# Regrouping the fp8 rounding of eight batches: one, three and four in place of one, one, three and three

## Chip, cores and metric

One NeuronCore of a Trainium2 chip runs the whole program. The metric is the device time of one execution in microseconds (us). The profile is one execution, recorded by the hardware profiler; its span runs from the first to the last instruction.

## The reference, cut to what matters

The input is `x` of shape (8, 256, 128), so eight batches of 256 tokens. Two layers follow each other, and each sub-layer is added to its input and normalised over the last axis:

```python
x = layernorm(x + L0_attn(x))   # gated linear attention, 8 heads, state scanned over the tokens
x = layernorm(x + L0_ffn(x))    # fp8 linear layer, below
x = layernorm(x + L1_attn(x))   # 16 heads; q, k, v are spike counts of 4 steps of a leaky neuron, then softmax
x = layernorm(x + L1_ffn(x))    # 2 shared experts and the best 2 of 16 routed ones, SiLU gated

def quant_fp8(x):               # L0_ffn: one scale for the WHOLE tensor
    amax = max(abs(x))
    scale = min(448 / max(amax, 1e-12), 448)
    return clip(x * scale, -448, 448).astype(float8_e4m3fn), 1 / scale

x_fp8, x_scale = quant_fp8(x2d); w_fp8, w_scale = quant_fp8(weight)
out = bfloat16(x_fp8 @ w_fp8.T * (x_scale * w_scale) + bias)
```

The spike count of a constant current over four steps is a count of fixed thresholds that the current exceeds; the kernel computes it so.

## The kernel before

There are two phases. The first loops over the eight batches with the gated linear attention. It leaves each batch's normalised tokens in `xa` (128 partitions, two chunks of 128 tokens a batch, 128 features) and its largest absolute value in `amax`. The scale of the fp8 rounding needs the maximum over all eight batches, so no batch can be rounded before the first phase is over. The second phase is a software pipeline of steps i = -1 to 9. In step i four parts of different batches stand beside each other, and `parts(i)` says which of them exist:

- ahead, batch i+1: fp8 linear layer, its layer norm (`arA`), q, k and v projections, thresholds (`over`, `spikes_qk`, `spikes_v`);
- core, batch i: attention scores, exponentials, sums of values;
- behind, batch i-1: output of the attention, layer norm, router;
- experts, batch i-2: up projections, gates, down projection, layer norm, store.

So step -1 has only ahead, step 0 ahead and core, step 1 ahead, core and behind, and from step 2 on all four run. Each engine has a program of its own, written by hand in a fixed order, and the engines meet at semaphores. An instruction that waits holds back everything behind it on its engine.

The fp8 rounding is done by VectorE in `quant(n, b0, b1)`, for batches b0 to b1-1 at once: five instructions of `quantize` (L921 to L925), each waiting for the one before, with the two temporaries in halves of `gT`, a tile of the first phase. The last one writes bf16 tokens into `q8` and raises the semaphore `q8_sb` by one. Batch 0 is rounded before the steps (`quant(0, 0, 1)`), batch 1 at the end of step -1, batches 2 to 4 in step 0 behind `ffn_end` and in front of the first threshold `over(0, 0, 2)`, and batches 5 to 7 in step 0 behind `spikes_v`.

What uses them, in step i: TensorE waits for `q8_sb` (L514) and for `vv_sb`, transposes the two chunks of batch i+1 (L521), ScalarE copies the result to `q8T` (L748), TensorE multiplies it by the weight (L529), VectorE scales it in `take_ffn` (L1078, tile `fb`) and goes on to the layer norm, whose result is `arA` (L995, written in `ffn_end`). TensorE transposes `arA` (L575), ScalarE copies it (L767), TensorE projects q and k (L582), ScalarE adds the bias (L775, tile `cur`), and VectorE starts on the thresholds (L1098) when `qk_sb` says that `cur` is there. `turn` (L1123, tile `tq`) is VectorE's transpose of the value sums; it frees `bank[4]`, for which TensorE's `values` (L486) waits. GpSimd computes the inverse deviations (L819, L820) and adds a bias to `xa` (L887).

Of the kernel before, what the change touches and what calls it, by code (L numbers as in the profile page):

```python
# [13 lines left out]
B, S, D = 8, 256, 128  # L14
# [77 lines left out]
def fused_layers(nc, a, out):  # L92
# [3 lines left out]
    with ExitStack() as ctx:  # L96
# [3 lines left out]
        def sem(name):  # L100
            return ctx.enter_context(nc.semaphore(name))
# [88 lines left out]
        q8_sb = sem("q8_sb"); q8T_ps = sem("q8T_ps"); q8T_sb = sem("q8T_sb"); f_ps = sem("f_ps"); f_rd = sem("f_rd")  # L190
# [95 lines left out]
        def _(pe):  # L286
# [204 lines left out]
            def step(i, par):  # L491
# [19 lines left out]
                if experts:  # L511
                    up(0)
                if ahead:
                    pe.wait_ge(q8_sb, i + 2 if isinstance(i, int) and i <= 1 else 4)  # L514
                    if not (isinstance(i, int) and i < 0):
                        pe.wait_ge(vv_sb, aa)
                    if behind and not (isinstance(i, int) and i < 2):
                        pe.wait_ge(lg_rd, cc)
                    bt = bank[5][:, 0:P].bitcast(BF16)
                    for c in range(C):  # L520
                        ins = nc.tensor.transpose(bt[:, c * P:(c + 1) * P],  # L521
                                                  q8[:, bass.ds(aa * 2 + c, 1), :].rearrange("p a d -> p (a d)"), identb[:])
                    ins.then_inc(q8T_ps, 1)
# [99 lines left out]
                if experts:  # L623
# [9 lines left out]
                    ins.then_inc(dn_ps, 1)  # L633

            steps(pe, step)


# [276 lines left out]
        def _(dve):  # L914
            V = nc.vector

            def quantize(ch, src, scale, y, m, dst):

                ch(V.tensor_scalar(y, src, scale, FP8_MAX, ALU.mult, ALU.min))  # L921
                ch(V.tensor_scalar(m.bitcast(U32), y.bitcast(U32), 0x7F800000, None, ALU.bitwise_and))
                ch(V.tensor_scalar(m, m, 2.0 ** -6, 1.5 * 2.0 ** 20, ALU.max, ALU.mult))
                ch(V.scalar_tensor_tensor(y, y, -FP8_MAX, m, ALU.max, ALU.add))
                return V.tensor_tensor(dst, y, m, ALU.subtract)  # L925
# [65 lines left out]
            def scaled(r, mvb, rs_, rs_ready, index, to):  # L991

                dve.wait_ge(rs_ready, index + 1)
                for c in range(C):
                    ins = V.tensor_scalar(to(c), r[:, c:c + 1, :], mvb[:, c, 0:1], rs_[:, 1, c:c + 1], ALU.subtract, ALU.mult)  # L995
                return ins
# [70 lines left out]
            def quant(n, b0, b1):  # L1067

                y, m = (gT[:, k].rearrange("p h t -> p (h t)")[:, 0:(b1 - b0) * S].rearrange("p (c d) -> p c d", d=D)
                        for k in range(2))  # L1070
                ch = Chain(dve, k_q, n, 4)
                quantize(ch, xa[:, b0 * C:b1 * C, :], sx[:, 2:3], y, m, q8[:, b0 * C:b1 * C, :]).then_inc(q8_sb, 1)
                ch.end()
# [7 lines left out]
            def ffn_end(aa):  # L1081

                if not (isinstance(aa, int) and aa < 1):
                    dve.wait_ge(x2T_ps, aa)
                    dve.wait_ge(xo_sb, aa)
                scaled(qy, amv, ars, ars_sb, aa, lambda c: arA[:, c:c + 1, :]).then_inc(x2_sb, 1)
# [38 lines left out]
            def attention_sum(cc):  # L1125

                dve.wait_ge(w_ps, cc + 1)
                dve.wait_ge(xo_sb, cc + 1)
                V.tensor_tensor(cr[:], bank[5][:, 0:S].rearrange("p (c d) -> p c d", c=C), xa[:, bass.ds(cc * 2, 2), :], ALU.add)\
                    .then_inc(w_rd, 1)  # L1130

            def project_b(cc, par):
                scaled(cr, cmv, crs, crs_sb, cc, lambda c: crA[:, par, c:c + 1, :]).then_inc(x3_sb, 1)
# [75 lines left out]
            def step(i, par):  # L1209
# [41 lines left out]
                    hidden(mm, 1, up_bank(i, 1))  # L1251
                if ahead:
                    ffn_end(aa)
                if behind:
                    attention_sum(cc)
                if experts:
# [7 lines left out]
                if behind:  # L1264
# [1 line left out]
                    variances(cmv, cbn, cmv_sb)  # L1266
                    rest.end()
                    project_b(cc, 1 - par)
                if isinstance(i, int) and i == 0:
                    quant(2, 2, 5)  # L1270
                if core and (behind or not ahead):
                    turn(i, 0)
                if ahead:
# [34 lines left out]
                    spikes_v(aa, 1 - par)  # L1308
                    lif.end()
                if isinstance(i, int) and i == 0:  # L1310
                    quant(3, 5, B)
                if behind:
                    route = Chain(dve, k_top, cc, 6)
                    route_begin(cc)
# [37 lines left out]
                if behind:  # L1352
                    route.meet()
                    route.link(route_norm())
                    route.end()
                if isinstance(i, int) and i < 0:
                    quant(1, 1, 2)
                if isinstance(mm, int) and mm == B - 1:

                    dve.wait_ge(yo_free, mm + 1)  # L1360
# [4 lines left out]
            one.meet()  # L1365
            one(V.tensor_tensor(scl[:], sx[:, 3:4], sw[:, 3:4], ALU.mult))
            steps(dve, step)


# [46 lines left out]
```

## Time and profile before

| quantity | value |
|---|---|
| median of the runs shown | 349.98 us |
| lowest and highest of the three | 341.47 and 350.32 us |
| the profiled execution itself | 341.61 us |
| its span, first to last instruction | 339.8 us |
| TensorE matmul busy in the span | 276.9 us (81%) |
| VectorE busy in the span | 209.9 us (62%) |
| ScalarE busy in the span | 182.1 us (54%) |
| GpSimd busy in the span | 112.5 us (33%) |

The profiled execution is 1.81 us longer than its span, and 8.37 us shorter than the median. Shares of busy time are averages over stages with different limits; the steps around the change fill some 45 us in the middle of the span.

### The profile page before, as it was taken

Reading aid. Unit: us, or ns where it says so; the run is one execution under the profiler, and the core shown is the slowest. Engines: PE = TensorE matmul, PEld = TensorE weight load, DVE = VectorE, ACT = ScalarE, POOL = GpSimd, SP = SyncE. Lnnn points to the kernel's source line nnn. Section 1 sums busy time; section 2 is a strip of 40 time slices with the busy share of each in tenths; the row PEclk is TensorE's granted clock in tenths of the full one; section 3 lists DMA queues with packets and bytes.
Section 4 is the critical chain, followed back from the end, with each engine's and each line's share of the span. In section 5 each row is a group of like instructions: output and inputs, shape, how many; then the busy total and the mean of one; then the engine's idle time right before and its main releaser. Section 6 shows DMA issues by size and latency. Waiting matters only on the chain.

```text
span 339.8 us, 6901 instructions
## 1 busy us (share of the span) xinstructions
PE 276.9 (81%) x2220; PEld 179.3 (53%) x2220; DVE 209.9 (62%) x678; ACT 182.1 (54%) x391; POOL 112.5 (33%) x183
## 2 busy tenths in 40 slices
PE   0987999999999999314558789999999999989583
PEld 0963657667565675202133345656465565658462
DVE  3136553543425444464698787979798887967663
ACT  1357444354453445001675687778868877772330
POOL 2001350624516151101111124453726454444441
PEclk9999999999999999955597999999999999999698
DMA  8800000000000000000000000000000000000001
GB/s 259 280 0 2 0 18 1 17 16 0 15 0 15 15 0 0 2 0 0 0 1 2 0 3 3 0 17 1 15 0 15 0 18 2 1 17 16 3 0 31
DMA packets 8391, 6.70 MB, mean 20 GB/s; under 512 B 769, under 2 KB 7681, under 8 KB 8369
## 3 DMA queue, kind: packets, MB, share of 16 engines
q1 hardware_dynamic: 7648, 5.04, 4.8%
q10 hardware_dynamic: 720, 1.38, 1.3%
q8 instruction: 12, 0.20, 0.2%
q14 instruction: 11, 0.08, 0.1%
HBM read 5.37 MB, written 1.05 MB: 19 GB/s over the span
## 4 chain that ended last, share of the span: by engine, by line
PE 51%; DVE 24%; issue 8%; POOL 7%; ACT 5%; DMA 2%; DVEq 1%; POOLq 0%; ACTq 0%; SPq 0%
PE bank L387 9%; PE bank L410 8%; PE bank L631 6%; PE bank L499 5%; DVE n L1099 3%; PE bank L360 3%; PE bank L343 3%; PE bank L438 2%; PE bank L398 2%; PE bank L486 2%; DMA gT<-x_dram 2%; DVE pp L1044 2%; PE bank L401 2%; ACT ee L721 2%; DVE tq L1123 1%
## 5 line engine op out<-in xcount | busy, mean ns | idle before, releaser
L721 ACT ACTIVATE ee<-bank 128x512 f32<-128x512 f32 x128 | 66.9, 604 | 7.4 <-PE bank L463 7.2
L499 PE MATMUL bank<-x3T,wup 128*128 128x256 f32 x160 | 42.4, 395 | 0.4 <-ACT cB L737 0.4
L486 PE MATMUL bank<-ee,va 128*32 128x256 f32 x512 | 37.1, 410 | 4.2 <-DVE tq L1123 4.1
L865 POOL TENSOR_TENSOR hc<-hb,cB 128x256 f32<-128x256 f32 x28 | 22.0, 786 | 35.0 <-DVE hb L1186 22.9
L499 PEld LDWEIGHTS bank<-x3T,wup 128*128 128x128 f32 x160 | 27.7, 190 | 9.1 <-issue 5.8
L387 PE MATMUL bank<-xT,amat 128*128 128x256 f32 x128 | 30.7, 391 | 1.5 <-ACT vs L679 1.5
L682 ACT ACTIVATE gT<-bank 128x512 f32<-128x512 f32 x32 | 19.1, 597 | 22.2 <-PE bank L387 22.2
L1044 DVE TENSOR_TENSOR pp<-bank,dd 128x512 f32<-128x512 f32 x32 | 20.6, 686 | 16.7 <-PE bank L410 16.7
L410 PE MATMUL bank<-gT,xT 128*128 128x512 f32 x64 | 30.2, 594 | 0.4 <-DVE fromT L979 0.4
L828 POOL TENSOR_TENSOR toT<-lpT,cst 32x1024 bf16<-32x1024 f32 (+1 forms) x14 | 26.2, 1892 | 1.6 <-issue 1.0
L733 ACT ACTIVATE th<-bank 128x256 f32<-128x256 f32 x40 | 15.3, 386 | 21.3 <-PE bank L499 21.1
L387 PEld LDWEIGHTS bank<-xT,amat 128*128 128x128 f32 x128 | 22.4, 189 | 7.9 <-ACT vs L679 1.9
L819 POOL TENSOR_SCALAR rstd<-mv 128x2 f32<-128x2 f32 x8 | 1.8, 225 | 68.2 <-DVE mv L988 68.2
L486 PEld LDWEIGHTS bank<-ee,va 128*32 128x32 f32 x512 | 14.5, 114 | 18.1 <-issue 7.0
L1023 DVE TENSOR_TENSOR rs<-bank,xs 128x256 f32<-128x256 f32 x8 | 3.4, 425 | 30.2 <-PE bank L360 30.2
L690 ACT ACTIVATE dd<-bank 128x512 f32<-128x512 f32 x32 | 17.4, 595 | 6.7 <-PE bank L401 6.7
L1099 DVE SCALAR_TENSOR_TENSOR n<-cur,n 128x512 bf16<-128x512 f32 (+1 forms) x32 | 19.7, 616 | 0.4
L631 PE MATMUL bank<-wdn,hc 128*128 128x128 f32 x128 | 18.3, 289 | 0.0
L463 PE MATMUL bank<-qn,km 32*128 32x256 bf16 x256 | 15.1, 293 | 3.7 <-ACT km L793 3.4
L1180 DVE SCALAR_TENSOR_TENSOR ha<-th,bank 128x256 f32<-128x256 f32 x40 | 16.2, 406 | 2.5 <-ACT th L733 2.5
L631 PEld LDWEIGHTS bank<-wdn,hc 128*128 128x128 f32 x128 | 17.0, 206 | 0.0
L995 DVE TENSOR_SCALAR crA<-cr,cmv,crs 128x128 f32<-128x128 f32 x16 | 8.0, 540 | 14.5 <-POOL crs L820 14.5
(193 smaller groups left out, 542.6 us busy)
## 6 DMA issues: line engine op xcount, KB each, us to landing
gT<-x_dram SPq DMA_DIRECT2D x2, 512.0 KB, 8.2
xs<-x_dram SPq DMA_DIRECT2D x8, 128.0 KB, 2.1
out_dram<-yo SPq DMA_DIRECT2D x8, 128.0 KB, 1.8
wup<-wup_dram SPq DMA_DIRECT2D x1, 640.0 KB, 5.4
wqT<-wqT_dram ACTq DMA_DIRECT2D x1, 512.0 KB, 4.5
wkT<-wkT_dram ACTq DMA_DIRECT2D x1, 512.0 KB, 5.5
wdn<-wdn_dram SPq DMA_DIRECT2D x1, 320.0 KB, 5.7
wqkvo<-wqkvo_dram SPq DMA_DIRECT2D x1, 256.0 KB, 4.8
```

Source lines behind the costliest of these rows:

```text
L387: ins = nc.tensor.matmul(bank[5 - r % 2][:, k * S:(k + 1) * S], amat[:, 2 * r + k, :], xT[:, par, :], start=True, stop=True)
L410: ins = nc.tensor.matmul(bank[k][:, :], xT[:, par, c * P:(c + 1) * P], gT[:, par, 4 * k:4 * k + 4, c * P:(c + 1) * P], start=True, stop=True)
L486: ins = nc.tensor.matmul(bank[4][32 * q:32 * q + 32, (g % 2) * S:(g % 2 + 1) * S], va[:, par, c, 4 * q + g, :], ee[:, g % 2, q, c, :], sta ...
L499: ins = nc.tensor.matmul(bank[bk][:, n * S:(n + 1) * S], wup[:, k, n, :], x3T[:, par, :], start=True, stop=True)
L631: ins = nc.tensor.matmul(bank[6][:, c * P:(c + 1) * P], src[:, k, c * P:(c + 1) * P], wdn[:, k, :], start=(k == 0), stop=(k == NBLK - 1))
L682: nc.scalar.activation(gT[:, par, 2 * r:2 * r + 2, :], bank[5 - r % 2][:, :].rearrange("p (h t) -> p h t", h=2), ACT.Copy).then_inc(g_sb, 1)
L690: ins = nc.scalar.activation(dd[:, c, 4 * k:4 * k + 4, :], bank[2 + k][:, :].rearrange("p (h t) -> p h t", h=4), ACT.Exp)
L721: ins = nc.scalar.activation(ee[:, g % 2, q], bank[q][:, :].rearrange("p (c t) -> p c t", c=C), ACT.Exp, scale=1.0 / (STEPS * STEPS * floa ...
L828: nc.gpsimd.tensor_tensor(toT[32:64, c], lpT[32:64, bass.ds(b * 2 + c, 1), :].rearrange("p a t -> p (a t)") .unsqueeze(1).to_broadcast([32 ...
L865: nc.gpsimd.tensor_tensor(hc[:, k], hb[:, k], cB[:, k - 1], ALU.mult).then_inc(hc_sb, 1)
L1044: ins = V.tensor_tensor(pp[:, c, 4 * k:4 * k + 4, :], bank[k][:, :].rearrange("p (h t) -> p h t", h=4), dd[:, c, 4 * k:4 * k + 4, :], ALU. ...
L1099: return V.scalar_tensor_tensor(to[:, lo:hi], cur[:, lo:hi], thr[n], before[:, lo:hi], ALU.is_gt, ALU.add)
```

## The change

The rounding of batches 1, 2 and 3 becomes one group, placed in step -1 behind `ffn_end(0)` and so in front of the first threshold of batch 0. The rounding of batches 4 to 7 becomes another, in step 0 behind `spikes_v`, where three batches stood. The group in the middle of step 0 and the one at the end of step -1 go. TensorE's wait is renumbered: step 0 and step 1 wait for two groups, later steps for three.

```diff
-                    pe.wait_ge(q8_sb, i + 2 if isinstance(i, int) and i <= 1 else 4)
+                    pe.wait_ge(q8_sb, i + 2 if isinstance(i, int) and i <= 0 else 2 if isinstance(i, int) and i == 1 else 3)
...
                 if ahead:
                     ffn_end(aa)
+                if isinstance(i, int) and i < 0:
+                    quant(1, 1, 4)
                 if behind:
                     attention_sum(cc)
...
                     project_b(cc, 1 - par)
-                if isinstance(i, int) and i == 0:
-                    quant(2, 2, 5)
                 if core and (behind or not ahead):
...
                 if isinstance(i, int) and i == 0:
-                    quant(3, 5, B)
+                    quant(2, 4, B)
...
-                if isinstance(i, int) and i < 0:
-                    quant(1, 1, 2)
```

## Rows read from the trace of the kernel before

**Rows 1.** The page's 40 slices: matmul busy share and granted TensorE clock, in tenths.

```profile
PE   0987999999999999314558789999999999989583
PEclk9999999999999999955597999999999999999698
```

**Rows 2.** Windows: busy time of each engine, granted clock (PEclk, 1.00 is 2.4 GHz).

```profile
143.40:170.60 27.20, 10.78 (x61) 4.54 (x61) 15.21 (x48) 7.70 (x17) 3.78 (x7) 0.50 0.00 0
...
177.50:180.80 3.30, 3.30 (x34) 1.31 (x38) 3.09 (x8) 1.94 (x5) 0.00 (x0) 0.50 0.02 5
180.90:184.20 3.30, 1.64 (x26) 0.52 (x19) 3.23 (x6) 3.30 (x8) 0.00 (x0) 1.00 0.00 0
184.30:187.70 3.40, 3.40 (x28) 1.65 (x24) 2.39 (x11) 0.02 (x1) 1.15 (x3) 0.50 0.00 0
```

**Rows 3.** The chain of waits from 160 to 192: start, length, engine, tile, line.

```profile
164.45 0.44 DVE q L925
...
182.05 0.96 DVE q L925
```

**Rows 4.** Timeline of VectorE, steps -1 to 1: start, length, then idle time and releaser.

```profile
153.52 0.60 DVE L995 TENSOR_SCALAR arA<-qy,amv,ars 128x128 f32<-128x128 f32 x2 [1.21 <-POOL ars L820]
158.32 0.43 DVE L1098 TENSOR_SCALAR n<-cur 128x512 bf16<-128x512 f32 x1 [4.20 <-ACT cur L775]
...
162.95 0.35 DVE L921 TENSOR_SCALAR gT<-xa,sx 128x256 f32<-128x256 f32 x1
...
169.37 0.60 DVE L995 TENSOR_SCALAR arA<-qy,amv,ars 128x128 f32<-128x128 f32 x2 [1.31 <-POOL ars L820]
169.88 0.62 DVE L921 TENSOR_SCALAR gT<-xa,sx 128x768 f32<-128x768 f32 x1
170.53 0.96 DVE L922 TENSOR_SCALAR gT<-gT 128x768 uint32<-128x768 uint32 x1
...
174.00 0.42 DVE L1098 TENSOR_SCALAR n<-cur 128x512 bf16<-128x512 f32 x1
...
179.22 0.61 DVE L921 TENSOR_SCALAR gT<-xa,sx 128x768 f32<-128x768 f32 x1
179.87 0.56 DVE L922 TENSOR_SCALAR gT<-gT 128x768 uint32<-128x768 uint32 x1
...
182.93 0.48 DVE L1078 SCALAR_TENSOR_TENSOR fb<-bank,scl,rows 128x256 bf16<-128x256 f32 x1
183.32 0.71 DVE L1123 STREAM_TRANSPOSE tq<-bank 128x512 f32<-128x512 f32 x1
```

**Rows 5.** Timeline of TensorE, steps -1 to 1.

```profile
155.34 2.07 PE L582 MATMUL bank<-x2T,wqkvo 128*128 128x256 f32 x4 [0.47 <-ACT x2T L767]
...
161.59 0.62 PE L463 MATMUL bank<-qn,km 32*128 32x256 bf16 x8 [2.03 <-ACT km L793]
164.93 0.39 PE L521 MATMUL bank<-identb,q 128*128 128x128 bf16 x2 [2.72 <-DVE q L925]
...
181.51 0.29 PE L529 MATMUL bank<-wfT,q8T 128*128 128x128 bf16 x2
...
184.18 1.86 PE L486 MATMUL bank<-ee,va 128*32 128x256 f32 x16 [1.37 <-DVE tq L1123]
...
187.81 0.41 PE L575 MATMUL bank<-cst,arA 128*128 128x128 f32 x2
```

**Rows 6.** Timeline of ScalarE, step 0.

```profile
162.64 1.05 ACT L721 ACTIVATE ee<-bank 128x512 f32<-128x512 f32 x2
165.36 0.38 ACT L748 ACTIVATE q8T<-bank 128x256 bf16<-128x256 bf16 x1 [1.67 <-PE bank L521]
...
172.94 0.87 ACT L775 ACTIVATE cur<-bank,cols 128x256 f32<-128x256 f32 x2
```

**Rows 7.** Timeline of GpSimd: the bias addition in steps -1 and 0.

```profile
154.27 0.72 POOL L887 TENSOR_TENSOR xa<-arA,rows 128x256 f32<-128x256 f32 x1 [0.79 <-DVE arA L995]
...
170.11 0.97 POOL L887 TENSOR_TENSOR xa<-arA,rows 128x256 f32<-128x256 f32 x1 [0.88 <-DVE arA L995]
```

## The prediction

> **What bounds the kernel now.** I read the page's slices first, to find the stage that the change touches. TensorE is busy in nine tenths of nearly every slice, except around slices 17 to 22, where its busy share falls to three to five tenths and its granted clock to five [rows 1]. That is the passage from the first phase to the steps of the second, some 140 to 190 us, and all four roundings lie in it. The busy shares of the whole span therefore say nothing about the change. In this passage no engine is full: it is one chain of short instructions that hop between engines, and what counts is which of them is last at each hop.
>
> So the next view is the chain of waits in that passage, then the timelines of VectorE, TensorE and ScalarE beside each other. The rounding stands on the chain three times: batch 1 ends at 164.45 + 0.44 = 164.89, batches 5 to 7 at 182.05 + 0.96 = 183.01 [rows 3], and between them batches 2 to 4 fill VectorE's time from 169.88 to the threshold at 174.00 [rows 4]. Three things are to be seen in the timelines. In step -1 VectorE writes `arA` until 154.12 and then sits idle for 4.20 us until ScalarE's `cur` releases the first threshold at 158.32 [rows 4]. In step 0 TensorE has finished the scores at 162.21 and sits idle for 2.72 us until the rounding of batch 1 is there [rows 5]. And the start of step 1 hangs on the last rounding: `fb` follows it at 182.93 although its matmul was done at 181.80, and `tq` follows `fb` at 183.32, for which TensorE waits idle for 1.37 us [rows 4, 5].
>
> **The change, part by part.** *Cost of a group.* One batch takes from 162.95 to 164.89, 1.94 us; three take from 179.22 to 183.01, 3.79 us [rows 3, 4]. The slope is (3.79 - 1.94)/2 = 0.93 us a batch, so four take about 4.72 us. The other group of three took 4.12 us from its start at 169.88 to the start of the threshold at 174.00, against 3.71 us from 179.22 to `fb` at 182.93 [rows 4].
>
> The difference of 0.41 us is one instruction: the second of the five took 0.96 us at 170.53 and 0.56 us at 179.87 [rows 4]. In the slow case GpSimd's bias addition ran across it, itself 0.97 us in place of 0.72 [rows 7]. The Trainium skill, SBUF — State Buffer, section "Who interferes with whom", says that VectorE and GpSimd share a pair of ports as an exclusive lock, and that a VectorE instruction in a two-port mode blocks until the other side is done; the two lengths agree with it. By that rule the meeting moves along with the rounding: in step -1 the bias addition starts at 154.27, right where the new group's first instructions lie [rows 7], and step 0 is rid of it.
>
> *Batches 1 to 3 in step -1.* The group can start when `arA` is issued, 0.51 us behind its start as in step 0 (169.88 against 169.37), so at 154.03. With the bias addition beside it, it lasts 4.12 us and lets the threshold go at 158.15; without, at 157.74. The threshold waits for `cur` until 158.32 [rows 4]. So I put it at nothing. The cover is VectorE's own idle time, and 0.17 us of it is left. Were a second of the five instructions to meet GpSimd at the same price, 0.41 - 0.17 = 0.24 us would stick out; it cannot bring a gain. That is its range, 0 to 0.24.
>
> *Batch 1 no longer in front of step 0.* Then `q8_sb` is there long before. TensorE can transpose at 162.2, right behind the scores, 2.7 us earlier. But ScalarE's order has the exponentials of the first half before the copy `q8T`, and those run from 162.64 to 163.69 [rows 6]. So the copy starts at about 163.65 in place of 165.36: 1.71 us, which is its idle time of 1.67 but for the overlap of the two. Everything down to `arA` hangs on this copy, so `arA` ends at 168.26 in place of 169.97.
>
> *Batches 2 to 4 no longer in front of the thresholds of step 0.* `cur` is written until 172.94 + 0.87 = 173.81 [rows 6], and the threshold came at 174.00 [rows 4]. In step -1 it followed `cur` by 0.03 us, so the group cost only about 0.16 us beyond what `cur` covers. Taking it out gives 0.16, and the threshold starts with the shifted `cur`: 173.84 - 1.71 = 172.13. Gain so far 1.87 us. An uncertain term is the q and k projection: earlier by 1.71 us, it falls into the stretch at half clock that lasted until 170.6 [rows 2]. In step -1, at that clock, it ended at 155.34 + 2.07 = 157.41, 3.29 us behind `arA` [rows 5]; so here at 168.26 + 3.29 = 171.55, while ScalarE is ready for `cur` at 172.94 - 1.71 = 171.23 [rows 6]. At worst 0.35 us with the hop are lost, and the gain lies between 1.52 and 1.87; I take 1.87, since a TensorE that idles less in this stretch speaks for no later a rise than before.
>
> *Four batches behind the thresholds of batch 1.* The group starts at 179.22 - 1.87 = 177.35 and lasts 0.93 us longer than the one of three, so `fb` can start at 182.93 - 1.87 + 0.93 = 181.99. The matmul that it reads would be done about 1.87 us earlier too, at 179.9, so VectorE stays last there. Behind the rounding on VectorE are queued `fb` and `tq`, and TensorE's `values` waits for the latter [rows 4, 5]. TensorE's idle time in front of it grows from 1.37 to 1.37 + 0.93 = 2.30 us.
>
> *Small edits.* Five VectorE instructions fewer are counted in the groups already. The renumbered wait costs nothing: in step 1 batch 2 is rounded since step -1, and in step 2 the third group ended before step 1 began. No DMA is moved.
>
> *Sum.* -1.71 - 0.16 + 0.93 = -0.94 us at the start of step 1. From there VectorE leads the chain to `arA`, and the later steps follow step 1 with no event of their own that could hold them. One place may give more: the transpose of `arA` started at 187.81 behind matmuls at half clock, while `arA` itself ended at 187.33 [rows 2, 5]; were those at full clock, up to 0.48 us more. Bounds of the sum: -0.94 + 0.24 + 0.35 = -0.35, and -0.94 - 0.48 = -1.42.
>
> Against its own time the profiled execution would go from 341.61 to 340.7 us. It lies near the lowest of the runs shown (341.47), and the median is 8.37 us above it, next to the highest. The profile shows nothing of what the longer executions did in those microseconds, and no edit here touches it as far as a row tells. So I put the same 0.9 us on the median: 349.98 - 0.94 = 349.0, while an execution like the profiled one gives 340.7.
>
> **The rivals.** *A, the clock comes earlier.* TensorE was granted 1.2 GHz from 143.4 to 170.6 with 10.78 us of work in 27.2, and again from 177.5 to 180.8 and from 184.3 to 187.7 [rows 2]; each drop followed an idle stretch, each rise a stretch of dense matmuls. The change takes 2.7 us of idle time out of step 0. If the clock then rises earlier and doesn't fall again at 184.3, the 3.40 us of matmul there take 1.7; part of it lies under VectorE, so some 0.5 to 1.5 more is won: -1.4 to -2.5, about 339.7 on the profile and 348.0 on the median. For it speaks the packed work; against it, that the idle time before 184 gets longer.
>
> *B, slower: the longer wait in step 1 keeps the clock down.* TensorE's idle time before `values` grows from 1.37 to 2.30 us. If TensorE then runs at 1.2 GHz not only from 184.3 to 187.7 but but for one such stretch more behind it, then 3.40 us of matmul, which that stretch holds [rows 2], cost up to 1.7 us more than at full clock, and two stretches 3.4. It decides from the point where the penalty exceeds 0.94: net +0.8 for one, +2.5 for two, so 350.8 or 352.5 on the median. Against it: both short stretches ended when TensorE had been busy all through them (3.30 of 3.30 us, 3.40 of 3.40). The Trainium skill, TensorE: Matmul & The Clock Gate, section "HAM oscillation — how this bites in real kernels", says that idle gaps between bursts throttle the clock again and that the next burst starts cold; the two drops agree with it, and by it B would be as likely as A.
>
> *C, no change at all.* The four batches at the end of step 0 give back what the front won: if the copy `q8T` gains less than 1.71 because ScalarE's exponentials go first in another order, or the group of three sticks out in step -1. From 0.94 down to nothing: 349.98. The idle time of 1.67 us in ScalarE's row speaks against it.
>
> **How the numbers follow.** The forecast, -0.35 to -1.42, has 0.57; A 0.17; B 0.14; C 0.12. The predicted time is 349.0. The range must hold the spread of the runs shown as well, since a median can fall on either end: from 341.47 - 2.5 = 339.0 to 350.32 + 0.8 = 351.1. All four cases lie within 2% of the same kind of execution (7 us), which is about what a measurement of this kernel can tell from no change. So within 2% has 0.91; faster 0.05 and slower 0.04 are left for the spread of 2.6% between the runs shown.
>
> **What would show it.** In the profile of the changed kernel: no idle time on VectorE between `arA` and the first threshold of step -1, and that threshold within 0.3 us of 158.3; TensorE's transposes of `q` right behind the scores in step 0; `q8T` directly behind two exponentials; the idle time of VectorE before the thresholds of step 0 at some 3.9 us, as `cur` is late there alone; `fb` of step 1 directly behind four batches of rounding of 4.6 to 4.8 us; TensorE idle for some 2.3 us before `values`. The prediction is wrong if the threshold of step -1 comes later than 158.6, if the second group of rounding is longer than 5.2 us, or if the granted clock between 165 and 200 differs by more than one such stretch.

## The result and the profile after

The changed kernel takes 346.18 us in the median (343.35 to 349.17, 20 executions), the kernel before, measured beside it, 347.25 us (341.33 to 350.69, 20 executions). The ratio of comparable executions is 1.0081, with a 95% interval from 1.0045 to 1.0118: slower by 0.8%, where a gain of 0.3% was forecast. That ratio leaves out executions more than 1.5% above the lowest of their own kernel, which keeps 8 of the 20 before (341.3 to 344.9) and 19 of the 20 after (343.35 to 348.45), so the median moves one way and the ratio the other. Over all 20 executions the means are 346.59 us before and 345.97 after. The profiled execution took 346.37 us, with a span of 344.6.

Everything below is counted from the first instruction that both programs run behind the first phase, the maximum over the batches (`sx`, L1058), and "behind sx" means that. "The end" is the end of the span. The first rows are of the changed kernel, VectorE's timeline (columns as in [rows 4]):

```profile
149.10 0.16 DVE L1058 TENSOR_REDUCE sx<-amax 128x1 f32<-128x8 f32 x1
...
157.32 0.60 DVE L995 TENSOR_SCALAR arA<-qy,amv,ars 128x128 f32<-128x128 f32 x2 [1.21 <-POOL ars L820]
157.84 0.61 DVE L921 TENSOR_SCALAR gT<-xa,sx 128x768 f32<-128x768 f32 x1
158.49 0.96 DVE L922 TENSOR_SCALAR gT<-gT 128x768 uint32<-128x768 uint32 x1
...
162.12 0.43 DVE L1098 TENSOR_SCALAR n<-cur 128x512 bf16<-128x512 f32 x1
...
168.26 0.48 DVE L1078 SCALAR_TENSOR_TENSOR fb<-bank,scl,rows 128x256 bf16<-128x256 f32 x1 [1.42 <-PE bank L529]
...
176.18 0.43 DVE L1098 TENSOR_SCALAR n<-cur 128x512 bf16<-128x512 f32 x1 [4.20 <-ACT cur L775]
...
181.42 0.74 DVE L921 TENSOR_SCALAR gT<-xa,sx 128x1024 f32<-128x1024 f32 x1
...
186.06 0.48 DVE L1078 SCALAR_TENSOR_TENSOR fb<-bank,scl,rows 128x256 bf16<-128x256 f32 x1
...
196.59 0.38 DVE L1098 TENSOR_SCALAR n<-cur 128x512 bf16<-128x512 f32 x1
...
341.55 0.60 DVE L995 TENSOR_SCALAR yo<-drA,dmv,drs 128x128 f32<-128x128 f32 x2 [1.30 <-POOL drs L901]
```

Of the kernel before, the same timeline has these rows that were not shown in [rows 4]:

```profile
145.30 0.16 DVE L1058 TENSOR_REDUCE sx<-amax 128x1 f32<-128x8 f32 x1
...
166.24 0.48 DVE L1078 SCALAR_TENSOR_TENSOR fb<-bank,scl,rows 128x256 bf16<-128x256 f32 x1 [1.36 <-PE bank L529]
...
191.54 0.38 DVE L1098 TENSOR_SCALAR n<-cur 128x512 bf16<-128x512 f32 x1
...
336.78 0.60 DVE L995 TENSOR_SCALAR yo<-drA,dmv,drs 128x128 f32<-128x128 f32 x2 [1.30 <-POOL drs L901]
```

Subtract the first row of each from the others. `sx` itself is 3.80 us later in the changed kernel, before any instruction of the change has run; from 12 to 45 us of the span, in the first phase, TensorE's mean granted clock was 1.00 in the profile of before and 0.84 in this one, from 45 to 140 us 1.00 in both. Behind `sx`, the first threshold stands at 13.02 in both; `fb` of step 0 at 20.94 before and 19.16 after; the threshold of step 0 at 28.70 and 27.08; `fb` of step 1 at 37.63 and 36.96. So the passage is 0.67 us shorter up to there. Then the threshold of step 1 stands at 46.24 before and at 47.49 after. Between `fb` and that threshold lie 8.61 us in the one and 10.53 in the other: 1.92 us are lost in step 1, and the end is 195.49 behind sx against 194.52, 0.97 us later. VectorE's last instruction, the last row of each, moves by the same 0.97.

TensorE's timeline of the changed kernel shows where:

```profile
165.95 0.39 PE L521 MATMUL bank<-identb,q 128*128 128x128 bf16 x2
167.83 0.40 PE L529 MATMUL bank<-wfT,q8T 128*128 128x128 bf16 x2 [1.48 <-ACT q8T L748]
...
187.31 1.93 PE L486 MATMUL bank<-ee,va 128*32 128x256 f32 x16 [2.16 <-DVE tq L1123]
...
192.13 2.07 PE L582 MATMUL bank<-x2T,wqkvo 128*128 128x256 f32 x4 [0.47 <-ACT x2T L767]
```

The first two rows are as forecast: the transposes no longer wait for the rounding, the next matmul waits for ScalarE's copy. The third has the longer wait for `tq`, 2.16 us for 1.37 in [rows 5]. The last is the projection of step 1 at 2.07 us, the length that it has at half clock [rows 5]. The windows of the changed kernel (columns as in [rows 2]) say so too:

```profile
147.80:178.50 30.70, 16.14 (x93) 7.40 (x93) 19.08 (x51) 10.76 (x24) 3.72 (x7) 0.50 0.00 0
178.60:185.20 6.60, 3.84 (x60) 1.50 (x52) 6.33 (x12) 6.36 (x15) 0.00 (x0) 1.00 0.01 2
185.30:195.60 10.30, 7.77 (x50) 3.81 (x50) 5.91 (x20) 4.52 (x10) 2.58 (x5) 0.50 0.00 0
195.70:202.30 6.60, 4.65 (x56) 2.82 (x52) 5.90 (x21) 4.37 (x11) 0.00 (x0) 1.00 0.01 2
202.40:205.80 3.40, 3.40 (x22) 1.78 (x18) 2.77 (x11) 2.28 (x6) 0.93 (x4) 0.50 0.01 2
```

From 185.3 to 195.6, right through step 1, TensorE was granted 1.2 GHz, and once more from 202.4 to 205.8. Before, step 1 had 3.4 us at that clock from 184.3 [rows 2] and ran at 2.4 GHz from 187.7 on:

```profile
187.70:200.00 12.30, 9.19 (x96) 5.26 (x92) 9.26 (x36) 9.81 (x23) 1.63 (x4) 1.00 0.01 2
```

### The profile page after: what moved, and what is told of

It reads as the page before. It is cut to its first block, busy times and chain, and to the rows that moved or that the text cites. A ratio compares the mean times of both kernels' runs of the same rounds, so it can differ in the third digit from the quotient of the medians.

```text
span 344.6 us, 6896 instructions
## 1 busy us (share of the span) xinstructions
PE 285.5 (83%) x2220; PEld 184.4 (54%) x2220; DVE 209.2 (61%) x673; ACT 182.1 (53%) x391; POOL 112.5 (33%) x183
## 4 chain that ended last, share of the span: by engine, by line
PE 55%; DVE 21%; issue 8%; POOL 7%; ACT 4%; DMA 2%; DVEq 1%; POOLq 0%; ACTq 0%; SPq 0%
PE bank L387 9%; PE bank L410 9%; PE bank L631 6%; PE bank L499 5%; PE bank L486 3%; DVE n L1099 3%; PE bank L360 3%; PE bank L343 3%; PE bank L438 2%; PE bank L398 2%; DMA gT<-x_dram 2%; DVE pp L1044 2%; PE bank L401 2%; PE bank L582 2%; DVE tq L1123 2%
## 5 line engine op out<-in xcount | busy, mean ns | idle before, releaser
L499 PE MATMUL bank<-x3T,wup 128*128 128x256 f32 x160 | 43.1, 400 | 0.4 <-ACT cB L737 0.4
L486 PE MATMUL bank<-ee,va 128*32 128x256 f32 x512 | 38.3, 422 | 3.2 <-DVE tq L1123 3.1
L387 PE MATMUL bank<-xT,amat 128*128 128x256 f32 x128 | 32.2, 406 | 0.0
L410 PE MATMUL bank<-gT,xT 128*128 128x512 f32 x64 | 31.8, 621 | 0.4 <-DVE fromT L979 0.4
L387 PEld LDWEIGHTS bank<-xT,amat 128*128 128x128 f32 x128 | 23.5, 198 | 6.8 <-ACT gT L682 1.6
L410 PEld LDWEIGHTS bank<-gT,xT 128*128 128x128 f32 x64 | 12.0, 199 | 9.2 <-issue 8.8
```

Of the source, the lines that this page charges most:

```text
L387: ins = nc.tensor.matmul(bank[5 - r % 2][:, k * S:(k + 1) * S], amat[:, 2 * r + k, :], xT[:, par, :], start=True, stop=True)
L410: ins = nc.tensor.matmul(bank[k][:, :], xT[:, par, c * P:(c + 1) * P], gT[:, par, 4 * k:4 * k + 4, c * P:(c + 1) * P], start=True, stop=True)
L486: ins = nc.tensor.matmul(bank[4][32 * q:32 * q + 32, (g % 2) * S:(g % 2 + 1) * S], va[:, par, c, 4 * q + g, :], ee[:, g % 2, q, c, :], sta ...
L499: ins = nc.tensor.matmul(bank[bk][:, n * S:(n + 1) * S], wup[:, k, n, :], x3T[:, par, :], start=True, stop=True)
```

## The experiments

Three theories stood against each other: the chain is shorter and the clock, which falls differently in each execution, decides the rest (1); the new order itself costs, by four batches in front of `fb` and `tq` (2); there is no difference but the spread of the executions (3).

### Is the profile of before what the order always does?

Both kernels were profiled again without any edit.

> The kernel before, unchanged, profiled once more: does the placing of TensorE's half-clock stretches in the passage repeat? Theory 1 (the clock falls differently in every execution, and the profile on which the prediction rested was a lucky one): behind sx the stretches lie elsewhere, and the time from fb of step 1 to the threshold of step 1 is over 9.5 us where it was 8.61. Theory 2 (the loss in step 1 is one of the new order): 8.6 us again, with the clock back at 2.4 GHz before the projection of step 1.

> The changed kernel, unchanged, profiled once more. Both theories expect the same times behind sx up to the first threshold of step 0 (within 0.5 us), as TensorE runs at 1.2 GHz there each time. Theory 1: the time from fb to the threshold of step 1 varies with the clock between 8.6 and 10.6 us. Theory 2: 10.5 us again.

The kernel before, profiled again (347.57 us), VectorE's timeline:

```profile
146.31 0.16 DVE L1058 TENSOR_REDUCE sx<-amax 128x1 f32<-128x8 f32 x1
...
184.12 0.48 DVE L1078 SCALAR_TENSOR_TENSOR fb<-bank,scl,rows 128x256 bf16<-128x256 f32 x1
...
194.79 0.38 DVE L1098 TENSOR_SCALAR n<-cur 128x512 bf16<-128x512 f32 x1
```

And its window over step 1, from 36 to 50 us behind sx, beside which the same window of the first profile is set:

```profile
182.31:196.31 14.00, 11.54 (x86) 5.49 (x81) 8.92 (x25) 6.23 (x14) 2.59 (x5) 0.63 0.00 0
```

```profile
181.30:195.30 14.00, 10.34 (x102) 5.23 (x94) 10.78 (x30) 8.24 (x19) 2.59 (x5) 0.88 0.00 0
```

The same program now needs 194.79 - 184.12 = 10.67 us where it needed 8.61, at a mean clock of 0.63 where it had 0.88, and it ends 199.47 us behind sx in place of 194.52. So the profile on which the prediction rested does not show what the order always does; of the three of this kernel it has the shortest step 1. The changed kernel, profiled again (343.52 us), has `fb` at 36.95, the threshold at 47.67 and the end at 195.56 behind sx. A third profile of each:

> The kernel before once more, for the placing of the half-clock stretches. If the placing varies with the execution: the threshold of step 1 between 46.2 and 48.5 us behind sx. If the profile of the prediction showed what the order always does: 46.2.

> The changed kernel once more. If the placing varies with the execution: the threshold of step 1 anywhere between 45.6 and 47.7 us behind sx. If its longer wait for tq always keeps the clock down in step 1: 47.5 to 47.7 a third time.

| kernel | profile | fb of step 1 | threshold of step 1 | end, behind sx |
|---|---|---|---|---|
| before | first | 37.63 | 46.24 | 194.52 |
| before | again | 37.81 | 48.48 | 199.47 |
| before | again, third | 37.81 | 48.47 | 199.44 |
| changed | first | 36.96 | 47.49 | 195.49 |
| changed | again | 36.95 | 47.67 | 195.56 |
| changed | again, third | 36.96 | 47.44 | 198.57 |

`fb` repeats within 0.2 us in each kernel, 0.67 to 0.86 us earlier in the changed one. What follows doesn't: it falls into good and bad placements. The changed kernel had the bad one in step 1 three times out of three, the kernel before twice. The placements already part before step 1. At sx all six profiles run at half clock; the first rise came 25.3 us behind sx in the first profile of before, and 29.2 to 29.8 us behind it in the other five. Among those five the changed kernel is ahead: its threshold of step 1 stands at 47.44 to 47.67, that of before at 48.47 and 48.48.

### Filler that holds the clock through the passage

In both kernels TensorE was given matmuls whose result nobody reads, at the places where it waits in the passage, and ten more in step 8 (into banks 4 and 6; `n` says how many stand before a wait). The cut shows the helper and one of its places, in the second version for the kernel before:

```diff
+            def busy(n, bk=6):
+                for _ in range(n):
+                    nc.tensor.matmul(bank[bk][:, :], identb[:], lpT[:, 0:4, :].rearrange("p n t -> p (n t)"), start=True, stop=True)
...
+                busy({-1: 13, 0: 10}.get(i, 0) if isinstance(i, int) else 0)
                 if ahead:
                     pe.wait_ge(q8_sb, ...)
```

A first version had too little of it:

> The kernel before, with 57 filler matmuls (bf16, 512 columns, some 0.22 us each at 2.4 GHz, result never read) on TensorE where it sat idle: behind the first phase, in steps -1, 0 and 1, and 10 more of them in step 8. Both theories expect the granted clock to stay at 2.4 GHz from 140 to 200 us of the span, the waits of the passage to stay where they are, and the passage to lose what the half clock cost it: 3 to 5 us off the kernel before, with less spread between executions. It is the base for the next kernel.

> The changed kernel with the same filler. Theory 1 (the new order saves 0.7 us of the chain up to step 1, and the clock of the passage, which falls differently, gave back more): with the clock held up it is 0.6 to 1.0 us faster than the kernel before with filler. Theory 2 (the new order itself costs: four batches in front of fb and tq of step 1): it stays 1 to 3 us slower than that one. Theory 3 (no difference but the spread of the executions): within 0.3 us of it.

The first threshold came at 11.40 behind sx before and at 12.40 after, but the clock still fell in step 0 in both, and in the changed kernel also in step 1. Median 341.64 us (341.3 to 342.2, 6 executions) against 347.62 for the kernel before without filler, ratio 0.9847 (0.9781 to 0.9914); the changed kernel with filler 343.6, ratio 0.9867 (0.9771 to 0.9964), both ratios to the kernel before without filler. As a test of the theories it fails, since the clock was not alike in the two. The second version had filler in all waits of the passage, with counts fitted to each kernel:

> The kernel before with more filler than the first time, so that TensorE has work in every wait from the end of the first phase to the end of step 1. The granted clock should stay at 2.4 GHz from sx to 50 us behind it; the first threshold comes some 11.4 us behind sx, fb of step 1 at about 35 us, the threshold of step 1 about 8.6 us behind that. The median is 340 to 342 us.

> The changed kernel with such filler, fitted to its own waits. At full clock cur of step -1 is there 1 us earlier, so the group of three sticks out by some 1.0 us and the first threshold comes 12.4 us behind sx. Theory 1: the copy of step 0 and the group taken out of its middle give that back and more, so that fb of step 1 comes 0.3 to 0.7 us earlier than in the kernel before with filler, and the threshold of step 1 8.6 us behind it: 0.3 to 0.7 us faster in all. Theory 2: with the clock up it still loses 1 to 2 us in step 1.

The windows of the two over the passage, the kernel before first, show 2.4 GHz throughout:

```profile
144.00:194.00 50.00, 40.10 (x313) 18.09 (x315) 35.82 (x95) 23.30 (x52) 7.07 (x13) 1.00 0.00 1
```

```profile
146.50:196.50 50.00, 40.12 (x313) 18.13 (x315) 35.02 (x91) 23.09 (x52) 7.05 (x13) 1.00 0.00 1
```

VectorE's timeline, kernel before with filler (line numbers are shifted by the added lines):

```profile
146.36 0.16 DVE L1082 TENSOR_REDUCE sx<-amax 128x1 f32<-128x8 f32 x1
...
157.76 0.43 DVE L1122 TENSOR_SCALAR n<-cur 128x512 bf16<-128x512 f32 x1 [3.01 <-ACT cur L799]
165.45 0.48 DVE L1102 SCALAR_TENSOR_TENSOR fb<-bank,scl,rows 128x256 bf16<-128x256 f32 x1 [1.14 <-PE bank L544]
173.21 0.42 DVE L1122 TENSOR_SCALAR n<-cur 128x512 bf16<-128x512 f32 x1
182.15 0.48 DVE L1102 SCALAR_TENSOR_TENSOR fb<-bank,scl,rows 128x256 bf16<-128x256 f32 x1
190.75 0.39 DVE L1122 TENSOR_SCALAR n<-cur 128x512 bf16<-128x512 f32 x1
```

and the changed kernel with filler:

```profile
148.90 0.16 DVE L1082 TENSOR_REDUCE sx<-amax 128x1 f32<-128x8 f32 x1
...
161.31 0.42 DVE L1122 TENSOR_SCALAR n<-cur 128x512 bf16<-128x512 f32 x1
167.32 0.48 DVE L1102 SCALAR_TENSOR_TENSOR fb<-bank,scl,rows 128x256 bf16<-128x256 f32 x1 [1.31 <-PE bank L544]
174.84 0.43 DVE L1122 TENSOR_SCALAR n<-cur 128x512 bf16<-128x512 f32 x1 [3.79 <-ACT cur L799]
184.72 0.48 DVE L1102 SCALAR_TENSOR_TENSOR fb<-bank,scl,rows 128x256 bf16<-128x256 f32 x1
193.32 0.39 DVE L1122 TENSOR_SCALAR n<-cur 128x512 bf16<-128x512 f32 x1
```

Behind sx the thresholds and `fb` stand at 11.40, 19.09, 26.85, 35.79 and 44.39 before, and at 12.41, 18.42, 25.94, 35.82 and 44.42 after; the ends at 191.86 and 191.93. Step 1 takes 8.60 us in both. So theory 2 falls: with the clock alike the new order loses nothing in step 1. And theory 1's gain is gone as well: at full clock `cur` of step -1 comes a microsecond earlier, VectorE waits 3.01 us for it and not 4.20, the group of three sticks out by 1.01 us, and the gain of 0.67 at `fb` of step 0 and 0.91 at the second threshold is given back by the group of four. The medians (341.16 and 342.58 us, 4 executions each, 337.5 to 342.8 together) are apart by less than the spread; of the 2.61 us between the two profiled executions (340.01 and 342.62), 2.54 lie before sx. Filler also stands in front of the transposes of `arA` in step 0, alike in both: they start 0.89 us behind the start of `arA`, 0.65 and 0.66 without filler.

### Filler in step 1 alone

Here the passage up to there runs at half clock (until 29.2 us behind sx before and 28.8 after), and filler stands only from the last wait of step 0 to the end of step 1. This is a summary of the places, not the lines themselves:

```diff
 busy({...}.get((i, g), 0))   # in values: before: (0, 2): 5, (1, 0): 5   changed: (0, 2): 2, (1, 0): 8
 busy({1: 2} / {1: 4} / {1: 2} / {1: 5})   # before aT_sb, x2_sb, qk_sb, and behind the router's matmuls
```

> The kernel before with filler only from the last wait of step 0 to the end of step 1; the passage before that runs at half clock as it did. If the clock in step 1 is what separates the executions of the kernel before, the time from fb to the threshold of step 1 is 8.6 us in every profile and the executions of this kernel spread less; mean some 2 us below the kernel before. If not, the spread stays.

> The changed kernel with filler in the same waits. If the loss of step 1 in the changed kernel (10.5 us from fb to the threshold, against 8.6) is the clock alone, it falls to 8.6 here, the first threshold stays at 13.0 us and the mean is 0.5 to 1.0 us below the same filler in the kernel before: what the chain saved. If the loss is in the order, it stays at 10 us or more and this kernel is over 1 us slower than that one.

Kernel before, then changed kernel, VectorE's timeline:

```profile
148.98 0.16 DVE L1078 TENSOR_REDUCE sx<-amax 128x1 f32<-128x8 f32 x1
...
186.78 0.48 DVE L1098 SCALAR_TENSOR_TENSOR fb<-bank,scl,rows 128x256 bf16<-128x256 f32 x1
195.39 0.38 DVE L1118 TENSOR_SCALAR n<-cur 128x512 bf16<-128x512 f32 x1
```

```profile
145.23 0.16 DVE L1078 TENSOR_REDUCE sx<-amax 128x1 f32<-128x8 f32 x1
...
182.19 0.48 DVE L1098 SCALAR_TENSOR_TENSOR fb<-bank,scl,rows 128x256 bf16<-128x256 f32 x1
190.80 0.38 DVE L1118 TENSOR_SCALAR n<-cur 128x512 bf16<-128x512 f32 x1
```

At 2.4 GHz (a granted clock of 1.00 in both) step 1 takes 8.61 us in both. `fb` stands at 37.80 and 36.96 behind sx, the threshold at 46.41 and 45.57, the end at 194.79 and 194.15: the 0.84 us that the chain saved stay through step 1, and 0.64 of them reach the end. The median falls from 347.71 us to 345.28 (343.36 to 346.14, 12 executions; ratio 0.9958, interval 0.9922 to 0.9995) and for the changed kernel to 342.68 (341.11 to 346.64, 6 executions; ratio 0.9865, 0.9784 to 0.9946). The 2.6 us between these two medians are not the change's: the profiled executions lie 4.36 us apart, and 3.75 of them are before sx. With the passage before it at half clock, theory 1 holds.

### The two parts alone

```diff
                     ffn_end(aa)
+                if isinstance(i, int) and i < 0:
+                    quant(1, 1, 2)
...
-                if isinstance(i, int) and i < 0:
-                    quant(1, 1, 2)
```

> One part of the change alone: the rounding of batch 1 goes in front of the first thresholds, batches 2 to 4 stay in the middle of step 0 and 5 to 7 at its end. No filler. Theory 1: fb of step 0 comes 1.7 us earlier behind sx, the threshold of step 0 and fb of step 1 some 1.6 us earlier (0.9 us more than with the whole change); what the clock makes of it varies. Theory 2: without the group of four the loss is gone, so it is faster than the kernel before by about 1.5 us. Theory 3: no difference.

`fb` of step 0 came 19.15 us behind sx, the threshold of step 0 at 27.08, `fb` of step 1 at 36.02, which is 1.61 us earlier than in the first profile of before. The threshold of step 1 stood at 46.61, with 10.59 us from `fb`: the bad placement again (1.2 GHz from 38.8 to 45.6 us behind sx), with 1.56 us of idle time in front of `values`, where the three profiles of before have 1.37 to 1.63. Median 344.26 us against 347.62, ratio 0.9924 (0.9877 to 0.9971).

```diff
-                    quant(3, 5, B)
+                    quant(3, 4, B)
```

> The other part of the change alone: the kernel before, with the last group taking batches 4 to 7 in place of 5 to 7 (batch 4 is rounded twice, with the same result). No filler. The chain theory: nothing changes behind sx up to the end of step 0's thresholds; fb of step 1 comes 0.93 us later and TensorE waits 0.9 us longer for tq, so it is 0.9 us slower than the kernel before in executions with the clock placed alike. If the longer wait itself keeps the clock down in step 1 (rival B of the prediction), it is 2 to 4 us slower and none of its executions comes near the lowest of the kernel before. If the order costs nothing, no difference.

`fb` of step 1 came 38.72 us behind sx, 0.91 us later than in the two further profiles of before, as the chain theory has it; the wait for `tq` was 2.62 us, and the end 200.3. Median 349.5 us against 347.36; the ratio of 0.9989 (0.9915 to 1.0063) doesn't decide. Two of its 12 executions, 343.45 and 343.8 us, had a mean clock of 0.932 and 0.933 against 0.909 to 0.914 for the rest, and were below the lowest of the kernel before that was measured beside it, 344.36. No trace of these two was kept; they suggest that the longer wait doesn't exclude the good placement.

### Other groupings

```diff
 # g_343: batches 1-3 in step -1, 4-6 in front of step 0's thresholds, 7 in step 1 in front of project_b
-                    quant(2, 4, B)        # end of step 0
+                    quant(2, 4, 7)        # in front of over(0, 0, 2), step 0
+                    quant(3, 7, B)        # step 1, behind variances
```

> Batches 1 to 3 where the change has them, 4 to 6 in front of the thresholds of step 0, where VectorE then sat idle for 4.2 us, and 7 in step 1 in front of the normalisation of batch 0; nothing at the end of step 0. No filler. Theory 1: fb of step 1 comes 2.5 to 2.9 us earlier behind sx than in the kernel before, and step 1 loses at most 0.7 us for batch 7; what the clock makes of it varies. Theory 2: faster than the kernel before by 2 to 3 us, since the group of four is gone. Theory 3: no difference.

`fb` of step 1 at 34.71 behind sx, 2.9 us earlier; step 1 then 10.25 us with batch 7 in it and the clock down for 3.4 us; end at 192.77. Median 341.88 us against 347.62, ratio 0.9859 (0.9771 to 0.9947).

> Batches 1 and 2 in step -1, 3 to 5 in front of the thresholds of step 0, 6 at the end of step 0 and 7 in step 1 where VectorE waits for the inverse deviation. No filler. The chain theory: the first threshold stays at 13.0 us behind sx, fb of step 0 at 19.2, fb of step 1 at about 35.2 (2.5 us earlier than before). The clock moves the total by some 3 us either way; the mean over executions is 3 to 5 us below the kernel before. If only the spread between executions counts, the mean is the same.

With batches 1 and 2, 3 to 5, 6, and 7 in the same places: `fb` of step 1 at 34.67, end at 195.97, in an execution that had one more stretch at half clock behind step 1 and waited longer in the last step (3.03 us for 1.70 in front of the last sum of experts). Median 342.48 us against 347.36, ratio 0.989 (0.9816 to 0.9964): not told apart from the one above. So an `fb` at the same place can have an end 3.2 us later.

> The same grouping with the filler, and with filler also in two waits of the first batch and two of step 9. With the clock up, two batches in step -1 fit in the 3.0 us for which VectorE waits, so the first threshold is at 11.4 to 11.6 us behind sx, fb of step 0 at 17.5, fb of step 1 at about 33; the end is 2.5 to 4 us nearer to sx than in the kernel before with filler (191.9). Median 336 to 338 us. If the order doesn't count once the clock is held, as between the two kernels with filler so far, the end is at 190 to 192.

> Batches 1 to 3, 4 to 6, 7 with the same filler. The group of three in step -1 should stick out by 1.0 us at full clock as in the changed kernel with filler (first threshold at 12.4 behind sx), so that it ends 0.6 to 1.0 us later than the kernel with batches 1 and 2 there. If sticking out costs nothing, the two end alike.

With filler the groupings count. For batches 1 and 2, 3 to 5, 6, 7 the first threshold stands at 11.47 behind sx, `fb` of step 0 at 17.84, `fb` of step 1 at 32.67, the end at 187.49, against 191.86 for the kernel before with filler. Of those 4.37 us 1.31 lie between the last two sums of experts (`drA`), which fell from 10.58 to 9.27 us. That need not be the filler in step 9: the kernel before without filler had 9.28 there in its first profile and 10.78 in the second. 3.06 us are already there at the first of these sums (65.66 against 68.72). Its median is 334.53 us (333.39 to 338.25, 6 executions), ratio to the kernel before 0.9699, interval 0.9618 to 0.978: it is below every execution of the changed kernel (343.35 and more). With batches 1 to 3 in step -1 the first threshold is at 12.40 and the end at 188.17, 0.68 us later, as expected; median 334.83 us, ratio 0.9707 (0.9611 to 0.9804). Two batches fit in the 3.0 us that VectorE waits at full clock, three don't.

## Why the prediction failed

*Right, by its own steps.* The group of three in step -1 cost nothing: the first threshold stood at 13.02 in both. The meeting with GpSimd moved along, 0.96 us for the second instruction of the group at 158.49, beside a bias addition from 158.07 that took 0.96 itself. The copy `q8T` came earlier and `fb` of step 0 by 1.78 us (1.71 in the sum). The group of four took 4.64 us from its start at 181.42 to `fb` at 186.06 (0.93 longer, as forecast).

*Off in size.* The threshold of step 0 gained 1.62 us, not 1.87: the projection fell into the half clock (2.08 us, for 1.13 before), as the lower bound of 1.52 allowed, and I had taken the upper, since less idle time spoke for no later a rise. The rise came 29.4 us behind sx for 25.3. With it the sum at `fb` of step 1 was 0.67 (0.84 in the pair with filler in step 1), not 0.94.

*The step that failed* is the one after the sum: "From there VectorE leads the chain to `arA`, and the later steps follow step 1 with no event of their own that could hold them." TensorE's clock is such an event. In step 1 it took 1.92 us, more than the change had won; with the clock held up in step 1 alone, the 1.92 us were gone and the gain stayed. I had taken the clock of one profiled execution as that of the kernel; run again, the same program had the stretches elsewhere and ended 4.9 us later. The one profiled execution of before near 341.5 us had the good placement. Four of the 20 executions of before lie there, and none of the 20 of the changed kernel came below 343.35. The ratio above 1 rests on these four: without them the same rule keeps nine of before, up to 347.43, with a mean of 346.12 for 345.80 after. In the later experiments none of 58 executions of the kernel before came below 344.36.

*Rival B* named what was seen, two stretches more in the passage (36.2 to 46.5 and 53.3 to 56.7 us behind sx, against 32.2 to 35.5 and 39.0 to 42.4), and I gave it 0.14. It is also what the prediction named as a sign of being wrong, a clock that differs by more than one stretch. For two stretches its price was +2.5 us; +0.97 was measured at the end. Its cause, the longer wait for `tq`, is not shown: the kernel before has as bad a placement in two profiles of three, the part without the longer wait had it too, and the part with the longer wait alone had two executions too short to fit it, of which no trace was kept. What stays open is whether the new order makes the good placement rarer, and so whether it is slower or faster over many executions; three profiles of each can't tell. The rest of the difference between the two first profiles, 3.80 us, lies before sx, where both programs are the same.

The range of 339.0 to 351.1 us held the median of 346.18 because it was as wide as the spread of the executions; that says nothing for the sum. That the medians differ by 1.07 us, near the 0.94 of the sum, is luck: each median falls into one or another group of executions, and the forecast of 349.0 started from a median of three, 349.98, which is 347.25 over 20. The direction for comparable executions was wrong. One reading at the start was loose: slices 17 to 22 of [rows 1] show 3, 1, 4, 5, 5 and 8 tenths of busy time, and a clock of five tenths in 18 to 20 only; no term of the sum uses it.

## What to carry to other kernels

When a profile shows an engine's clock or any other outside state changing inside the stage at issue, profile the unchanged kernel a second time before summing microseconds on it; a gain of 0.3% can't be read off one execution when others of the same program end 5 us later. To judge an order of work, hold the state still first (here filler work in the waits) and compare both orders so. And a gap that hides work is only as long as the work that makes it: with the producer at full speed the 4.2 us became 3.0, and what had been free stuck out.

## What the runs showed of the hardware

Some 70 matmuls whose results nobody reads, placed in TensorE's waits and in step 8, made the kernel before 1.5% faster in the first version, though the clock still fell in step 0. More of them, together with a regrouping, came to 3.0%, at a mean granted clock of 0.97 from 145 to 195 us where the first profile of before had 0.50 from 143.4 to 170.6. I had expected 3 to 5 us from the first version; it took 6.0 us off the median (347.62 to 341.64), and the best order without filler 5.7 (to 341.88). And the clock fell at other times in the first phase as well, though the instructions there are the same. In the first profile of before, with a mean granted clock of 1.00 from 12 to 45 us, `sx` came at 145.30; at 0.95 and 0.90 it came at 146.17 (changed) and 146.31 (before), at 0.84 at 148.94 (before) and 149.10 (changed).
